# Metaformer block on one core: the opening and round 0 laid in another order, V times output weights in row tiles ahead of the first K

## The chip, the cores and the metric

The kernel runs on one core of a Trainium2 chip. The metric is the device time of one execution in microseconds (us). Three executions of the kernel before took 786.6, 787.63 and 787.77 us; the median is 787.63 us.

The engines are named as the profile names them: PE is TensorE's matmul, PEld its weight loads, DVE is VectorE, ACT is ScalarE, POOL is GpSimd, SP is SyncE, whose queue issues all the loads and stores here. SBUF is the on-chip memory, PSUM the eight banks that TensorE writes.

## The reference

x has 16 images of 128 channels by 1024 pixels. All of it is float32.

```python
x = x + conv(_ln_c(x))            # linear attention, 8 heads of 32
#   qkv = w_qkv (768 x 128) times x;  k = softmax of k over the pixels
#   context[h] = k[h] v[h]^T;  out = context^T q;  out = w_out (128 x 256) times out + b_out
t = tokens of x                   # 16 x 1024 tokens of 128
feat = mean over the images of _ln_t(t)
w = softmax(feat @ Wr + br)       # 8 experts, weights by pixel
h = relu(bn1(ln_t(t) @ W1[e] + b1[e]));  h = relu(bn2(h @ W2[e] + b2[e]))
y = h @ Wo[e] + bo[e];  t = t + sum over e of w[., e] * y
```

## The kernel before

It is written engine by engine: each engine has its own list of instructions, and semaphores tie them. The order of each list is the order of the code; nothing is reordered by a scheduler.

**Stages.** An opening loads image 0 and the weights, then 16 rounds of attention follow, one for each image, and then 128 slots of the experts (16 images by 8 experts, three layers). A bridge between rounds and slots works out the routing. Round t is the function `step(t, ...)` of each engine; `rounds` (line 206) calls it.

**A round on TensorE** (line 422): the keys K of the image (`k_half` twice, line 563, twelve products of 128x512: every operand is split into a high and a low float32r part, three products each); the head products of the image before (`heads_out`, line 498); the turn of the image three ahead into tokens (`turn_x`, line 484); eight pairs of turns of the exponentials (`turn_e`, line 583); four steps of the sum g = x times exp(k) (`add_g`, line 597); the rows of the norm's scale and shift turned (`turn_rows`, line 516). In round t the image t-1 gets its attention matrix applied (`add_m`).

**A round's data path for the next image.** The rows of 1/std that `turn_rows` makes are moved by ACT (`move_rows`), stored to DRAM by SP and loaded back spread over 128 partitions (line 348). POOL multiplies the next image by them (`scale_x`, line 1351), ACT makes its high part (`high_part`, line 844), DVE its low part (`xn_lo`, line 1062), and then K of the next round may start.

**V and the output weights.** Attention needs, for each head h, the product of V's weights of that head and the output weights of that head. Before, ACT spreads the turned output weights over four column blocks, each masked to one head's 32 rows by a mask `heads` that is loaded for this (`spread_wout`, line 865), and TensorE makes two products of 128x512 over all 128 rows (`product_by_head`, line 491). They run behind K of image 0, and ACT moves them to SBUF (`move_by_head`, line 860).

**The experts' first weights.** `spread_scales` (line 530) turns the eight columns of the batch norm's scale into rows in p_chan (PSUM banks 2 and 3), DVE multiplies W1 by them (`scale_weights`, line 1085), then `shift_weights` (line 536) makes, for each expert, minus the mean of the scaled weights over channels plus the shift column T1: two float32 products into one PSUM block, the second one with the identity. DVE adds that to W1 (line 1046). `shifts_through_wo` (line 545) sends the second norm's shift through Wo; DVE adds bo to it (`bo_full`, line 1043), and `add_g(0, 0, 0)` waits for that, because both lie in the same PSUM bank. These steps all lie in round 0.

**Opening.** TensorE turns image 0 into tokens, runs five products that keep it busy (`keep_running`), turns the output weights (line 688) and K's weights (line 693), spreads image 0's 1/std (line 697) and turns image 1 (line 700). DVE takes statistics, subtracts the mean of K's weights (`centre(2, 2, 0)`), makes their low part (line 1188), subtracts the mean of V's weights (`centre(4, 2, 1)`), and scales image 0 (`scale_first`, line 1070).

PSUM by name: p_tok is banks 0 and 1, p_chan 2 and 3, p_k 4 and 5, p_e 6, p_g 7; p_late is p_e and p_g together. K of a round goes to p_k and p_tok.

## Time and profile before

| what | value |
|---|---|
| median of three executions | 787.63 us (786.6 to 787.77) |
| the profiled execution's own time | 788.47 us |
| its span, first to last instruction | 786.7 us |
| PE busy | 765.5 us, 97% of the span |
| POOL busy | 641.7 us, 82% |
| DVE, ACT busy | 532.0 us, 438.4 us |
| mean granted TensorE clock | 0.993 |

The profiled execution lies 0.84 us (0.11%) above the median; 1.8 us of its time lie outside the span. The busy shares are averages over stages: opening, 16 rounds, a bridge, 128 slots. A busy PE is not a PE without gaps, since products overlap in the pipeline; the distance from one row's start to the next row's start says what a product costs.

### The profile page before, as it was taken

The numbers are of one execution on the slowest core, as the hardware profiler recorded it, in microseconds if no ns is written. First come the engines' busy times: TensorE is split into PE (matmuls) and PEld (weight loads), VectorE is DVE, ScalarE is ACT, GpSimd is POOL, SyncE is SP. The second block draws the span as 40 slices with busy tenths as digits, with TensorE's granted clock in tenths as the row PEclk, the third lists the DMA queues.
The fourth block names the chain that finished last, engine by engine and source line by source line (L and its number), as shares of the span: only waits on it lengthen the run. The fifth ranks groups of instructions, "written<-read, shape, count | busy, mean of one in ns | idle before, by whom it ended". The sixth has DMA issues, their size and how long they took to land.

```text
span 786.7 us, 11860 instructions
## 1 busy us (share of the span) xinstructions
PE 765.5 (97%) x3863; PEld 624.9 (79%) x3863; DVE 532.0 (68%) x907; ACT 438.4 (56%) x610; POOL 641.7 (82%) x406
## 2 busy tenths in 40 slices
PE   7999999999898999999999999999999999999998
PEld 6788888887675788888888888888888888888886
DVE  5678888889768666656666565666656666566665
ACT  4676767677754655455454554545545455454543
POOL 6357889898978498888888888888888888888874
PEclk9999999999999999999999999999999999999999
DMA  7344544445340513032130321303213031130100
GB/s 223 106 171 155 191 139 185 149 173 216 108 136 28 200 72 135 16 119 92 41 133 4 130 75 58 133 0 133 83 50 133 0 133 67 66 134 1 54 27 28
DMA packets 27264, 80.60 MB, mean 102 GB/s; under 512 B 3120, under 2 KB 8152, under 8 KB 27232
## 3 DMA queue, kind: packets, MB, share of 16 engines
q1 hardware_dynamic: 27232, 80.20, 28.8%
q8 instruction: 17, 0.28, 0.1%
q14 instruction: 15, 0.12, 0.1%
HBM read 63.13 MB, written 17.06 MB: 102 GB/s over the span
## 4 chain that ended last, share of the span: by engine, by line
PE 88%; DVE 7%; ACT 2%; issue 1%; POOL 1%; DMA 0%; POOLq 0%; DVEq 0%; SPq 0%; ACTq 0%
PE psum L615 65%; PE psum L605 6%; PE psum L579 5%; PE psum L560 3%; PE psum L593 3%; PE psum L511 1%; DVE st L1099 1%; DVE rawmax L1136 1%; PE psum L502 1%; PE psum L513 1%; PE psum L512 1%; DVE terms L1124 1%; DVE terms L1120 1%; PE psum L460 1%; DMA route_all<-in_x 0%
## 5 line engine op out<-in xcount | busy, mean ns | idle before, releaser
L1146 DVE SCALAR_TENSOR_TENSOR h_lo<-psum,h_hi 128x1024 fp32r<-128x1024 f32 x128 | 156.8, 1225 | 191.4 <-ACT h_hi L912 191.4
L912 ACT ACTIVATE h_hi<-psum 128x1024 fp32r<-128x1024 f32 x128 | 131.4, 1026 | 236.7 <-PE psum L615 236.7
L1383 POOL TENSOR_TENSOR h_lo<-w_raw,h_hi 128x1024 fp32r<-128x1024 f32 x64 | 154.6, 2418 | 40.0 <-ACT h_hi L931 40.0
L615 PE MATMUL psum<-h_hi,w_hi 128*128 128x512 f32 x382 | 119.8, 395 | 1.1 <-ACT route_all L924 1.1
L1167 DVE SCALAR_TENSOR_TENSOR w_raw<-psum,minus_t,route_all 128x1024 f32<-128x1024 f32 x93 | 118.6, 1276 | 2.3 <-POOL h_lo L1383 2.3
L615 PE MATMUL psum<-h_hi,w_lo 128*128 128x512 f32 x382 | 119.9, 395 | 0.0
L615 PE MATMUL psum<-h_lo,w_hi 128*128 128x512 f32 x382 | 118.9, 393 | 0.0
L1383 POOL TENSOR_TENSOR xn_lo<-feat_most,xn_hi 128x1024 fp32r<-128x1024 f32 x31 | 75.1, 2421 | 33.9 <-ACT xn_hi L931 33.9
L615 PEld LDWEIGHTS psum<-h_lo,w_hi 128*128 128x128 f32 x382 | 72.3, 189 | 16.6
L615 PEld LDWEIGHTS psum<-h_hi,w_hi 128*128 128x128 f32 x382 | 71.8, 189 | 16.9 <-ACT route_all L924 1.3
L615 PEld LDWEIGHTS psum<-h_hi,w_lo 128*128 128x128 f32 x382 | 72.3, 189 | 15.8
L1383 POOL TENSOR_TENSOR xn_lo<-w_raw,xn_hi 128x1024 fp32r<-128x1024 f32 x32 | 77.6, 2424 | 1.5 <-ACT xn_hi L931 1.5
L615 PE MATMUL psum<-xs_hi,w_hi 128*128 128x512 f32 x252 | 78.5, 393 | 0.0
L615 PE MATMUL psum<-xs_hi,w_lo 128*128 128x512 f32 x252 | 78.5, 393 | 0.0
L615 PE MATMUL psum<-xs_lo,w_hi 128*128 128x512 f32 x252 | 77.9, 390 | 0.0
L931 ACT CAST h_hi<-w_raw 128x1024 fp32r<-128x1024 f32 x64 | 66.6, 1041 | 0.0
L1331 POOL TENSOR_TENSOR norms<-terms,const 128x16 f32<-128x16 f32 (+1 forms) x21 | 48.5, 2309 | 10.3 <-DVE terms L1130 10.3
L615 PEld LDWEIGHTS psum<-xs_lo,w_hi 128*128 128x128 f32 x252 | 47.3, 188 | 10.8
L615 PEld LDWEIGHTS psum<-xs_hi,w_hi 128*128 128x128 f32 x252 | 47.1, 188 | 10.7 <-issue 1.0
L615 PEld LDWEIGHTS psum<-xs_hi,w_lo 128*128 128x128 f32 x252 | 47.3, 188 | 10.2
L904 ACT ACTIVATE route_all<-psum,negmax 128x1024 f32<-128x1024 f32 x32 | 35.7, 1116 | 34.5 <-DVE negmax L1139 33.6
L1136 DVE TENSOR_REDUCE rawmax<-psum 128x1 f32<-128x512 f32 x64 | 42.6, 687 | 15.6 <-PE psum L579 15.4
(220 smaller groups left out, 1474.5 us busy)
## 6 DMA issues: line engine op xcount, KB each, us to landing
rows<-rows_scratch SPq DMA_DIRECT2D x16, 1024.0 KB, 7.1
x_res<-in_x SPq DMA_DIRECT2D x16, 512.0 KB, 4.4
x_scratch<-x_res SPq DMA_DIRECT2D x16, 512.0 KB, 2.7
xs_in<-x_scratch SPq DMA_DIRECT2D x16, 512.0 KB, 5.1
x_res<-x_scratch SPq DMA_DIRECT2D x16, 512.0 KB, 3.4
out<-x_res SPq DMA_DIRECT2D x15, 512.0 KB, 2.6
w_raw<-rows_scratch SPq DMA_DIRECT2D x11, 512.0 KB, 3.8
z_early<-in_x SPq DMA_DIRECT2D x8, 512.0 KB, 3.6
```

Of the source, the lines that this page charges most:

```text
L560: mm = pe.transpose(dst[0:rows, 128 * n:128 * (n + 1)], chunk(n), ident[:])
L579: mm = pe.matmul(k_out[j][:, px], w[:, half], xs[p][:, px], start=w is wkT_hi and xs is xn_hi, stop=xs is xn_lo)
L605: mm = pe.matmul(p_g[:, 0:LATENT], x_tokens[r][:, chunk, :], ekT[:, chunk, :], start=chunk == 0, stop=chunk == CHUNKS - 1)
L615: mm = pe.matmul(dst[:, px], w[:, which, e, :], part[:, px], start=first and w is w_hi and part is hi, stop=last and part is lo, skip_grou ...
L904: nc.scalar.activation(ek[j], k_out[j], ACT.Exp, bias=negmax[:, j:j + 1], accum_out=sums[p][:, j:j + 1]).then_inc(exp_done, 1)
L912: nc.scalar.activation(h1_hi[r][:], z1[r] if src is None else src, ACT.Relu).then_inc(h1_hi_done, 1)
L931: nc.scalar.copy(h2_hi[r][:], h2w[r]).then_inc(h2_hi_done, 1)
L1136: nc.vector.tensor_reduce(rawmax[:, j, n:n + 1], k_out[j][:, BANK * n:BANK * (n + 1)], AX.X, ALU.max).then_inc(max_done, 1)
L1146: nc.vector.scalar_tensor_tensor(out=h1_lo[r][:], in0=z1[r] if src is None else src, scalar=0.0, in1=h1_hi[r][:].bitcast(F32), op0=ALU.max ...
L1167: nc.vector.scalar_tensor_tensor(out=h2w[k % RING], in0=z, scalar=minus_t2[:, e:e + 1], in1=weights, op0=ALU.max, op1=ALU.mult).then_inc(h ...
L1331: ins = nc.gpsimd.tensor_tensor(norms[:, k, RSTD, ks], terms[:, VARIANCE, ks], const[:, MINUS_HALF].rearrange("p (k n) -> p k n", k=2)[:, ...
L1383: nc.gpsimd.tensor_tensor(h2_lo[r][:], h2w[r], h2_hi[r][:].bitcast(F32), ALU.subtract).then_inc(h2_lo_done, 1)
```

## The change

It touches the opening and round 0 alone, and one load.

- **Products by head in row tiles.** The mask `heads` is no longer loaded, and `spread_wout` is gone. ACT copies the turned output weights once (`woutT`). `products_by_head` makes eight products of 128x128, each over one head's 32 rows alone, the four heads of one half to four different banks, ahead of the first K. ACT's two copies to SBUF (`move_by_head`) take two banks each, and both stand ahead of round 0.
- **Scale spread ahead of the first K.** `spread_scales(p_chan, S1)` moves there too. POOL signals S1 with one small copy more (`scale1_done`).
- **Image 1 turned earlier** on TensorE, ahead of K's weights, and copied earlier on ACT.
- **DVE centres V's weights** ahead of K's low part instead of behind it.
- **Shifts through Wo** stand right behind the first K; DVE makes `bo_full` right behind the two maxima.
- **T1 turned into the shift sum:** in `shift_weights` the product of the T1 column with the identity becomes a turn (`pe.transpose`) that comes first, and the mean is added to it. The step stands ahead of `add_g(0, 0, 0)`, and the turn of image 3 stands behind `add_g` 2.

```diff
-            sp.dma_start(heads[:], heads_in).then_inc(attn_w, 16)
...
                 if at(t, 0):
-                    pe.wait_ge(copy1_done, 2)
-                    product_by_head(0)
-                    product_by_head(1)
-                    pe.wait_ge(wk_moved, 1)
-                    pe.wait_ge(first_cols_done, 1)
-                    spread_scales(p_chan, S1)
-                    pe.wait_ge(by_head_moved, 1)
+                    pe.wait_ge(expert_w, 6 * 16)
+                    shifts_through_wo()
                     turn_rows(-1, 3, p_e)
                     turn_x(2, 2, 1)
...
                 turn_e(t, 2)
                 if at(t, 0):
-                    pe.wait_ge(expert_w, 6 * 16)
-                    shifts_through_wo()
+                    shift_weights()
                 add_g(t, r, 0)
                 turn_e(t, 3)
+                add_g(t, r, 1)
+                add_g(t, r, 2)
                 if at(t, 0):
-                    shift_weights()
                     turn_x(3, 3, 1)
-                for i in range(1, 4):
-                    add_g(t, r, i)
+                add_g(t, r, 3)
                 turn_rows(t, r, p_e)
...
+            def products_by_head():
+                for j in range(2):
+                    for h, bank in enumerate((p_tok[:, 0:BANK], p_tok[:, BANK:PIXELS], p_e, p_g)):
+                        rows_of_head = slice(HEAD_DIM * h, HEAD_DIM * (h + 1))
+                        mm = pe.matmul(bank[:, 128 * j:128 * (j + 1)], wqkv_sb[rows_of_head, 4 + j, :],
+                                       woutT[rows_of_head, 128 * j:128 * (j + 1)], start=True, stop=True)
+                mm.then_inc(by_head_done, 1)
...
                 for e in range(EXPERTS):
-                    pe.matmul(p_chan[:, 128 * e:128 * (e + 1)], minus_mean[:], w_raw[:, 0, e, :], start=True, stop=False)
-                    mm = pe.matmul(p_chan[:, 128 * e:128 * (e + 1)], cols[:, T1, e:e + 1].to_broadcast([128, 128]), ident[:],
-                                   start=False, stop=True)
+                    pe.transpose(p_chan[:, 128 * e:128 * (e + 1)], cols[:, T1, e:e + 1].to_broadcast([128, 128]), ident[:])
+                    mm = pe.matmul(p_chan[:, 128 * e:128 * (e + 1)], minus_mean[:], w_raw[:, 0, e, :], start=False, stop=True,
+                                   skip_group_check=True)
...
+                if at(t, 0) and j == 1:
+                    pe.wait_ge(by_head_moved, 1)
...
-            spread_wout(0)
+            act.wait_ge(wT_done, 1)
+            nc.scalar.copy(woutT, p_chan[:, BANK:BANK + LATENT]).then_inc(wout_turned, 1)
...
             centre(2, 2, 0).then_inc(wk_centred, 1)
+            centre(4, 2, 1).then_inc(w_centred, 1)
             dve.wait_ge(wk_hi_done, 1)
             nc.vector.tensor_tensor(wkT_lo[:], p_chan[:, 0:LATENT], wkT_hi[:].bitcast(F32), ALU.subtract).then_inc(wk_moved, 1)
-            centre(4, 2, 1).then_inc(w_centred, 1)
```

The opening on TensorE, from the turn of the output weights (wout_sb) on; route_all with in_loaded1 is image 1, norms image 0's 1/std, wqkv_sb the weights of K (line 693) or V. Before:

```order
L688 MATMUL psum<-ident,wout_sb 128x128 [waits attn_w]
L693 MATMUL psum<-ident,wqkv_sb 128x128 [waits wk_centred]
L560 MATMUL psum<-ident,norms 128x128 [waits ln_done]
L560 MATMUL psum<-ident,route_all 128x128 [waits in_loaded1]
L579 MATMUL psum<-xn_hi,wkT_hi 128x512 [waits wk_moved,copy1_done,xn0_lo_done]
```

Now:

```order
L686 MATMUL psum<-ident,wout_sb 128x128 [waits attn_w]
L556 MATMUL psum<-ident,route_all 128x128 [waits in_loaded1]
L693 MATMUL psum<-ident,wqkv_sb 128x128 [waits wk_centred]
L556 MATMUL psum<-ident,norms 128x128 [waits ln_done]
L528 MATMUL psum<-ident,cols 128x128 [waits scale1_done,wout_turned,wk_moved]
L489 MATMUL psum<-xs_in,wqkv_sb 128x128 [waits x0_scaled,w_centred,copy1_done]
L577 MATMUL psum<-xn_hi,wkT_hi 128x512 [waits wk_moved,copy1_done,xn0_lo_done]
```

The turn of image 1 moved two places up, and the spread scale (cols) and the products by head (xs_in holds woutT) stand between the spread 1/std and the first K.

Round 0 on TensorE behind the first K, up to the last step ahead of the second; t_diag is the shift that goes through Wo, the first of route_all with exp_done a turn of exponentials, route_all,xT a step of `add_g`. Before:

```order
L495 MATMUL psum<-xs_in,wqkv_sb 128x512 [waits wout_spread,w_centred,copy1_done]
L533 MATMUL psum<-ident,cols 128x128 [waits first_cols_done,wk_moved]
L522 MATMUL psum<-ident,norms 24x128 [waits ln_done,by_head_moved]
L560 MATMUL psum<-ident,z_early 128x128 [waits copy1_done,exp_done,in_loaded2]
L593 MATMUL psum<-ident,route_all 128x128 [waits rows_moved,exp_done]
L550 MATMUL psum<-w_raw,t_diag 8x128 [waits by_head_moved,t2_ready,expert_w]
L605 MATMUL psum<-route_all,xT 128x256 [waits bo_full_done,e_moved]
L593 MATMUL psum<-ident,route_all 128x128 [waits e_moved]
L540 MATMUL psum<-w_raw,minus_mean 128x128 [waits scaled]
L541 MATMUL psum<-ident,cols 128x128
L560 MATMUL psum<-ident,z_early 128x128 [waits copy1_done,exp_done,in_loaded3]
```

Now:

```order
L546 MATMUL psum<-w_raw,t_diag 8x128 [waits by_head_moved,t2_ready,expert_w]
L517 MATMUL psum<-ident,norms 24x128 [waits ln_done]
L556 MATMUL psum<-ident,z_early 128x128 [waits copy1_done,exp_done,in_loaded2]
L591 MATMUL psum<-ident,route_all 128x128 [waits rows_moved,exp_done]
L536 MATMUL psum<-ident,cols 128x128 [waits first_cols_done,scaled]
L537 MATMUL psum<-w_raw,minus_mean 128x128
L603 MATMUL psum<-route_all,xT 128x256 [waits bo_full_done,e_moved]
L591 MATMUL psum<-ident,route_all 128x128 [waits e_moved]
L603 MATMUL psum<-route_all,xT 128x256 [waits e_moved]
L556 MATMUL psum<-ident,z_early 128x128 [waits copy1_done,exp_done,in_loaded3]
```

The products by head and the spread scale left, the shift through Wo took their place, and the shift sum (cols, minus_mean) took the place of the shift through Wo.

On DVE in round 0, from the two maxima of K (rawmax, negmax) to the statistics of image 2, before:

```order
L1139 TENSOR_SCALAR negmax<-rawmax 128x1 [waits max_done]
L1078 TENSOR_REDUCE w_mean<-wqkv_sb 128x2
L1089 TENSOR_TENSOR w_raw<-w_raw,psum 128x1024 [waits bcast_done,expert_w]
L1099 BN_STATS st<-xs_in 128x6 [waits copy1_done]
L1130 TENSOR_TENSOR terms<-terms 128x8 [waits terms_done]
L1043 TENSOR_TENSOR bo_full<-psum,bo_sb 8x128 [waits wo_t2_done]
L1046 TENSOR_TENSOR w_raw<-w_raw,psum 128x1024 [waits scaled,shift_done]
```

Now:

```order
L1140 TENSOR_SCALAR negmax<-rawmax 128x1 [waits max_done]
L1035 TENSOR_TENSOR bo_full<-psum,bo_sb 8x128 [waits wo_t2_done]
L1079 TENSOR_REDUCE w_mean<-wqkv_sb 128x2
L1090 TENSOR_TENSOR w_raw<-w_raw,psum 128x1024 [waits bcast_done,expert_w]
L1100 BN_STATS st<-xs_in 128x6 [waits copy1_done]
L1131 TENSOR_TENSOR terms<-terms 128x8 [waits terms_done]
L1047 TENSOR_TENSOR w_raw<-w_raw,psum 128x1024 [waits scaled,shift_done]
```

`bo_full` moved from behind the statistics of image 2 to ahead of the centring of Q's weights.

## Rows read from the trace of the kernel before

**Rows 1.** The page's chain of work that ended last, shares by engine.

```profile
PE 88%; DVE 7%; ACT 2%; issue 1%; POOL 1%; DMA 0%; POOLq 0%; DVEq 0%; SPq 0%; ACTq 0%
```

**Rows 2.** Busy us (count) of PE, PEld, DVE, ACT, POOL; clock, DMA, by stretch.

```profile
25.46:34.80 9.34, 8.44 (x61) 7.91 (x62) 3.98 (x14) 4.01 (x6) 4.33 (x3) 1.00 0.31 117
48.14:60.77 12.63, 12.63 (x90) 10.58 (x88) 10.47 (x36) 9.93 (x19) 6.54 (x4) 1.00 0.47 169
```

**Rows 3.** Timeline of DVE in the opening: start, us, line, operation [idle before].

```profile
11.13 0.42 DVE L1188 TENSOR_TENSOR wkT_lo<-psum,wkT_hi 128x256 fp32r<-128x256 f32 x1 [0.94 <-ACT wkT_hi L939]
11.47 0.41 DVE L1078 TENSOR_REDUCE w_mean<-wqkv_sb 128x2 f32<-128x256 f32 x1
12.46 1.28 DVE L1074 TENSOR_TENSOR route_all<-route_all,psum 128x512 f32<-128x512 f32 x2
15.34 1.64 DVE L1099 BATCH_NORM_STATS2 st<-route_all 128x6 f32<-128x128 f32 x8 [0.21 <-ACT route_all L842]
```

**Rows 4.** Timeline of PE in the opening.

```profile
6.51 2.34 PE L528 MATMUL psum<-minus_mean 128*128 128x128 f32 x10
10.98 1.09 PE L560 MATMUL psum<-ident,norms 128*128 128x128 f32 x8 [0.29 <-POOL norms L1331]
14.57 0.50 PE L579 MATMUL psum<-xn_hi,wkT_hi 128*128 128x512 f32 x1 [1.63 <-DVE xn_lo L1193]
```

**Rows 5.** SP's issue of image 1, and time to landing of the three loads into route_all.

```profile
4.60 0.43 SPq L314 DMA_DIRECT2D route_all<-in_x  x1
DMA to landing us min/median/max: 3.5/3.7/5.0
```

**Rows 6.** Timeline of PE in round 0, first K's end to the second K's start.

```profile
17.46 1.88 PE L495 MATMUL psum<-xs_in,wqkv_sb 128*128 128x512 f32 x4
19.18 1.04 PE L533 MATMUL psum<-ident,cols 128*128 128x128 f32 x8
22.09 1.53 PE L593 MATMUL psum<-ident,route_all 128*128 128x128 f32 x12 [0.33 <-ACT route_all L904]
23.55 1.91 PE L550 MATMUL psum<-w_raw,t_diag 128*8 128x128 f32 x16
26.36 1.10 PE L605 MATMUL psum<-route_all,xT 128*128 128x256 f32 x4 [0.90 <-DVE bo_full L1043]
27.73 0.39 PE L540 MATMUL psum<-w_raw,minus_mean 128*128 128x128 f32 x2
27.96 0.39 PE L541 MATMUL psum<-ident,cols 128*128 128x128 f32 x2
34.80 0.48 PE L579 MATMUL psum<-xn_hi,wkT_hi 128*128 128x512 f32 x1
```

**Rows 7.** Timeline of PE: `heads_out`, eight products to 32-partition column blocks.

```profile
38.62 0.64 PE L502 MATMUL psum<-feat_most,gT 128*32 128x128 f32 x16
```

**Rows 8.** Timelines in round 0: W1 scaled (DVE); image 1 scaled (POOL), high, low part.

```profile
21.70 1.21 DVE L1089 TENSOR_TENSOR w_raw<-w_raw,psum 128x1024 f32<-128x1024 f32 x1
26.69 2.35 POOL L1355 TENSOR_TENSOR route_all<-route_all,xs_in 128x1024 f32<-128x1024 f32 x1 [7.07 <-DVE terms L1130]
29.08 1.04 ACT L848 CAST xn_hi<-route_all 128x1024 fp32r<-128x1024 f32 x1 [0.31 <-POOL route_all L1355]
32.65 1.22 DVE L1062 TENSOR_TENSOR xn_lo<-route_all,xn_hi 128x1024 fp32r<-128x1024 f32 x1
```

**Rows 9.** Timelines in round 1: POOL's power of the variance, and a low part on DVE.

```profile
44.38 1.63 POOL L1331 TENSOR_TENSOR norms<-terms,const 128x8 f32<-128x8 f32 x1
45.52 1.23 DVE L1062 TENSOR_TENSOR xn_lo<-z_early,xn_hi 128x1024 fp32r<-128x1024 f32 x1 [0.33 <-ACT xn_hi L848]
```

**Rows 10.** Timeline of PE: K of round 15, from its first product to the step behind it.

```profile
216.83 0.65 PE L579 MATMUL psum<-xn_hi,wkT_hi 128*128 128x512 f32 x1 [1.86 <-DVE xn_lo L1062]
...
221.37 0.64 PE L502 MATMUL psum<-feat_most,gT 128*32 128x128 f32 x16
```

**Rows 11.** The stretch over that K, columns as in rows 2.

```profile
217.00:220.50 3.50, 3.50 (x9) 2.73 (x10) 1.51 (x3) 0.00 (x0) 3.36 (x5) 0.51 1.01 276
```

More of the change, by code:

```diff
@@ L685, in _ @@
             keep_running(5)
-            pe.wait_ge(attn_w, 4 * 16)
+            pe.wait_ge(attn_w, 3 * 16)
             for j in range(2):
@@ L690, in _ @@
             mm.then_inc(wT_done, 1)
+            pe.wait_ge(in_loaded[1], 16)
+            turn(p_late, lambda n: x_in[1][:, 128 * n:128 * (n + 1)]).then_inc(tx_done, 1)
             pe.wait_ge(wk_centred, 1)
@@ L1032, in step @@
                 if at(t, 0):
+                    dve.wait_ge(wo_t2_done, 1)
+                    nc.vector.tensor_tensor(bo_full[:], p_g[0:EXPERTS, 256:384], bo_sb[:], ALU.add).then_inc(bo_full_done, 1)
                     centre(0, 2, 2)
@@ L1040, in step @@
                 if at(t, 0):
-                    dve.wait_ge(wo_t2_done, 1)
-                    nc.vector.tensor_tensor(bo_full[:], p_g[0:EXPERTS, 256:384], bo_sb[:], ALU.add).then_inc(bo_full_done, 1)
                     dve.wait_ge(shift_done, 1)
```

48 lines of the change are left out of this document (23 added, 25 removed).

## The prediction

> **What bounds the kernel now.** I read the chain of waits first: PE carries 88% of it [rows 1]. The busy times by stretch show where PE is not dense: round 2 is PE from end to end (12.63 of 12.63), while the rest of round 0 leaves it 0.9 of 9.34 idle [rows 2]. As the later rounds are PE after PE, what the second K gains in its start should travel to the end. So the question is one time: K of round 1 starts at 34.80 [rows 6]. I followed the timelines of PE, DVE, ACT and POOL back from there. Three links set it. In the opening PE waits 1.63 us for DVE before the first K [rows 4], and DVE itself waits 0.94 for K's high weights and centres V's weights only behind that [rows 3]. In round 0 the exponentials follow the first K's maxima. Then PE does the shift through Wo from 23.55 and stands idle 0.90 until DVE has made bo_full [rows 6].
>
> **1. The opening, -1.1.** DVE's idle 0.94 runs from 10.19 to 11.13. The centring of V's weights takes from 11.47 to 12.46, 0.99 [rows 3]; moved into the idle time it ends at about 11.2, and K's low part follows until 11.6. The scaling of image 0, at 12.46 before, can then start as soon as half of the spread 1/std is there: PE turns it from 10.98, eight in 1.09 [rows 4], so the first four are done by about 11.6. POOL's extra small copy ahead of it costs it next to nothing, since POOL was waiting there. I take 11.65, 0.8 earlier. Image 1's statistics on DVE also lose the wait of 0.21 for ACT's copy and the overlap of some 0.08 that back-to-back rows have [rows 3], because ACT now copies image 1 ahead of the two casts: 15.34 becomes about 14.25, 1.1 earlier. What hangs on them in a row (rest of the statistics, maxima, exponentials, row loads) moves by the same 1.1.
> The new wait here is PE's, for image 1, with K's weights queued behind it. Its load was issued at 4.60 and landed 5.0 later, at 9.6 (the longest of the three is the whole image, the others are halves) [rows 5]; one load less stands ahead of it now, so 9.3 to 9.6. Eight turns cost 0.11 each in the row of 10.98, but the passes of L528 before them stand 0.23 apart [rows 4], where L540's stand 0.11 apart [rows 6]: these are the two clock levels, 1.2 and 2.4 GHz. At the higher one the turn ends at 10.2 to 10.5, and K's weights, centred at 10.19, lose 0 to 0.3. At the lower one it ends at 11.4, K's weights lose 1.2, and the opening gains nothing or loses 0.2. I take no loss, since by 10.98 the higher level was there; ends: -1.1 and +0.2.
>
> **2. Products by head and scale spread leave the stretch behind the first K.** There they took 1.72 (17.46 to 19.18) and about 0.9 [rows 6]. The spread now runs from about 12.0 to 12.9, in PE's idle time before the first K. It can't be late: it needs only S1 and K's low part. The eight products follow at 12.95, when DVE has read the banks they write. Row tiles are not in this trace. The nearest row is heads_out: eight products to four column blocks, 16 passes in 0.64 [rows 7]; the other bound is 16 whole passes of 0.11, 1.8 [rows 6]. I take 0.6, by the nearer row. The first K could start at 13.75 anyway (its low part, 14.57 less 0.8); with 1.8 it starts at 14.75. Even that is covered: DVE takes up the maxima only behind image 1's statistics, at about 16.7, and needs the first half of K, 1.7 after its start. So this part is counted at nothing. If that cover were gone, 1.0. ACT's two moves of the products fall between its casts and the first exponential, where it waited before.
>
> **3. The shift through Wo leaves the stretch behind the turns, -2.8.** It now stands right behind K (16.65 to about 18.5), where PE then waits for the exponentials anyway. All six expert loads must have landed by then; nothing in the trace waits for them. Between 23.55 and 26.36 it took 1.9 and the idle 0.90 [rows 6]: 2.81 in all go. The wait does not come back elsewhere: bo_full now stands on DVE ahead of the centring, and delays the scaled W1 by 0.25. That ended at 22.91 [rows 8], so now at 22.1; PE wants it when the turns end, at 22.45.
>
> **4. The shift sum, -0.9.** Eight products with the identity, two passes each (27.73 to 27.96 is 0.23 for the two of L540) [rows 6], become eight turns of 0.11: 8 x 0.11 = 0.9. Turns and products follow each other without a gap in L593 to L605 and back. Ends: -0.9, and 0 if a turn ahead of a sum costs two passes.
>
> **5. What is late next, +0.3.** By PE alone the second K starts at 34.80 - 1.1 - 2.8 - 0.9 = 30.0. But it also needs image 1's low part. POOL's scaling names DVE as its releaser, yet DVE's statistics were done by then; it waited for the row load. It ended at 29.04, ACT's high part at 30.12 [rows 8]. Earlier by 1.1 that is 29.0, and with 1.22 on DVE the low part is there at 30.3. So K starts at 30.3: -4.5.
> DVE would make it while POOL still works on its power (about 27.95 to 29.6). In round 1 the same pair overlaps: POOL from 44.38 for 1.63, DVE's low part from 45.52 for 1.23, no longer than the 1.22 without POOL [rows 8, 9]. I add nothing.
> The Trainium skill (SBUF — State Buffer, "Who interferes with whom") says that a DVE instruction with two SBUF inputs and a GpSimd instruction that reads SBUF shut each other out for the whole instruction. By that the low part would begin at 29.6 and the sum would be 0.55 smaller, 783.9; the trace's pair disagrees for this operation.
>
> **6. Round 1, +0.2.** Image 3's statistics (1.64, as in rows 3) now lie between that low part and the maxima of the second K, so DVE reaches the maxima some 0.5 later behind K's start. Most of it falls into waits of ACT and PE that are there already; I give back 0.2.
>
> **Sum:** -1.1 - 2.8 - 0.9 + 0.3 + 0.2 = -4.3. Against the profiled execution's own 788.47 that is 784.2. It lies 0.84 above the median of the runs, 787.63, so for the median 783.3. About 0.2% (1.6 us) is what a measurement of this kernel can tell from no change.
>
> **The rivals.**
> *The opening gains nothing* (image 1's turn at 1.2 GHz, or its load late). Then PE alone gives 31.1, the low part 31.4: -3.4, and +0.2: 784.4. For it: the 0.23 passes until 8.85 [rows 4]. Against: the row of 10.98.
> *The clock stays low through the first K.* The new opening has more turns ahead of K than before. K at half clock took 4.54 in round 15 (216.83 to 221.37, clock 0.51) [rows 10, 11], half of 2.4 GHz, against 2.89 in round 0 (14.57 to 17.46) [rows 4, 6], 1.65 more. With an opening that gains nothing, the shift through Wo then ends near 21.2, the turns start 0.9 late, and -2.6 is left: 785.0. Against: by the row of 10.98 the turns stood 0.11 apart, and PE's idle times in the opening get shorter, not longer.
> *Given back in the bridge.* PE waited 1.86 before that K of round 15, and the clock fell. Two more such stretches of 1.65 would leave -1.0: 786.6, which can't be told from no change. For it: the three runs differ by 1.2. Against: nothing past round 1 is changed.
> *Slower: row tiles that neither overlap nor pipeline.* The 16 passes then run one by one ahead of the first K, and everything queues behind them. 0.6 is planned, 1.2 is covered (part 2). It becomes slower by 0.2% when they last 4.3 + 1.6 + 1.2 longer, 7.7 in all, 0.48 a pass. A pass that meets an empty array takes 0.50 [rows 4]: 16 x 0.50 = 8.0, and 789.2. Against: column blocks ran 16 passes in 0.64 [rows 7].
> *It doesn't do what it says:* the turn costs as much as the product. Then PE gives 30.9 and the time is 783.9, inside the forecast's own range.
>
> **How the numbers follow.** Forecast 0.62, opening without gain 0.15, low clock 0.06, given back 0.11, slower 0.06. Faster: 0.62 + 0.15 + 0.06 = 0.83; same 0.11; slower 0.06. The forecast's own range goes from -4.8 (parts 5 and 6 cost nothing) to -3.7 (turn as dear as a product); with 0.6 for the scatter of the runs, 782.2 to 784.5. The range reaches on to the two next cases and leaves out the last two: 781.9 to 785.6.
>
> **What would show it.** Right: the second K starts at 30 to 31, the first at 13.7 to 14.0, no idle time of PE behind bo_full, 16 passes of the products in about 0.6, and from the second K on the same distances as before. Wrong: K's weights turned later than 10.5, products above 1.8, a new wait of PE for the expert loads or of round 1 for its rows, or a later stage that is longer than before.

## The result, and the profile after

| | kernel before | changed kernel |
|---|---|---|
| median, us (20 executions each) | 787.5 (785.78 to 789.2) | 784.41 (782.59 to 786.78) |
| ratio, 95% interval | | 0.9967 (0.9958 to 0.9976) |
| profiled execution, us | 788.47 | 782.59 |
| its span, us; mean granted clock | 786.7; 0.993 | 780.8; 0.998 |

Faster, by 2.6 us with 1.9 to 3.3 as the interval (the ratio times 787.5). The forecast was 4.3, the medians lie 3.1 apart, and the one pair of profiles shows 5.9; that pair flatters the change, since the profiled execution of the changed kernel is the shortest of its 20. A second set of runs (below) gave 0.9952 (0.9935 to 0.997), 3.8 us. So the sign is settled; the size is what the experiments are about.

The timeline of PE in the changed kernel, from image 1's turn to the second K: start us, us, engine, line, operation, count [idle before <- releaser].

```profile
9.30 1.09 PE L556 MATMUL psum<-ident,route_all 128*128 128x128 f32 x8 [0.82 <-DMA route_all<-in_x]
10.23 0.38 PE L693 MATMUL psum<-ident,wqkv_sb 128*128 128x128 f32 x2
10.71 1.09 PE L556 MATMUL psum<-ident,norms 128*128 128x128 f32 x8
11.64 1.04 PE L528 MATMUL psum<-ident,cols 128*128 128x128 f32 x8
12.83 0.73 PE L489 MATMUL psum<-xs_in,wqkv_sb 32*128 32x128 f32 x16 [0.16 <-DVE route_all L1075]
13.52 0.50 PE L577 MATMUL psum<-xn_hi,wkT_hi 128*128 128x512 f32 x1
...
16.51 1.92 PE L546 MATMUL psum<-w_raw,t_diag 128*8 128x128 f32 x16
18.35 0.28 PE L517 MATMUL psum<-ident,norms 128*24 128x128 f32 x1
...
20.75 1.53 PE L591 MATMUL psum<-ident,route_all 128*128 128x128 f32 x12 [0.34 <-ACT route_all L903]
22.11 0.27 PE L536 MATMUL psum<-ident,cols 128*128 128x128 f32 x1
22.22 0.39 PE L537 MATMUL psum<-w_raw,minus_mean 128*128 128x128 f32 x2
22.44 0.27 PE L536 MATMUL psum<-ident,cols 128*128 128x128 f32 x1
...
24.77 1.03 PE L603 MATMUL psum<-route_all,xT 128*128 128x256 f32 x4
...
30.19 0.50 PE L577 MATMUL psum<-xn_hi,wkT_hi 128*128 128x512 f32 x1 [0.38 <-DVE xn_lo L1063]
```

Read beside [rows 4, 6]: the idle time of 1.63 ahead of the first K is gone and filled by the spread scales and the 16 passes; the shift through Wo (16.51) stands where PE waited for the exponentials; nothing waits for bo_full, and `add_g` at 24.77 follows the shift sum without a gap. The sum of turn and product takes 0.33 a pair (22.11 to 22.44) where two products took 0.45 (27.73 [rows 6] to 28.18). What ends last is now the low part on DVE, 0.38 behind PE. The next pair's first product, timeline of PE in the kernel before:

```profile
28.18 0.39 PE L540 MATMUL psum<-w_raw,minus_mean 128*128 128x128 f32 x2
```

The other engines' rows that answer to [rows 3, 8], timelines of the same kernel:

```profile
11.05 0.42 DVE L1190 TENSOR_TENSOR wkT_lo<-psum,wkT_hi 128x256 fp32r<-128x256 f32 x1 [0.27 <-ACT wkT_hi L939]
11.40 1.28 DVE L1075 TENSOR_TENSOR route_all<-route_all,psum 128x512 f32<-128x512 f32 x2
14.00 1.64 DVE L1100 BATCH_NORM_STATS2 st<-route_all 128x6 f32<-128x128 f32 x8
19.14 0.34 ACT L877 ACTIVATE rows_out<-psum,row_bias 24x128 f32<-24x128 f32 x1
20.54 1.21 DVE L1090 TENSOR_TENSOR w_raw<-w_raw,psum 128x1024 f32<-128x1024 f32 x1
25.43 2.37 POOL L1357 TENSOR_TENSOR route_all<-route_all,xs_in 128x1024 f32<-128x1024 f32 x1 [7.16 <-issue]
27.75 1.64 POOL L1333 TENSOR_TENSOR norms<-terms,const 128x8 f32<-128x8 f32 x1
27.83 1.05 ACT L853 CAST xn_hi<-route_all 128x1024 fp32r<-128x1024 f32 x1 [0.72 <-POOL route_all L1357]
28.91 1.23 DVE L1063 TENSOR_TENSOR xn_lo<-route_all,xn_hi 128x1024 fp32r<-128x1024 f32 x1 [2.72 <-ACT xn_hi L853]
```

And the stretches that answer to [rows 2] (PE, PEld, DVE, ACT, POOL busy; clock; DMA), the same work in both kernels:

```profile
21.49:30.19 8.70, 8.32 (x61) 7.44 (x58) 5.13 (x19) 5.50 (x12) 3.96 (x2) 1.00 0.58 182
43.57:56.18 12.61, 12.61 (x89) 10.56 (x88) 10.42 (x36) 9.93 (x19) 6.50 (x4) 1.00 0.47 169
```

Round 2 is PE from end to end again and as long as it was (12.61 and 12.63). The second K stands at 30.19 instead of 34.80, K of round 2 at 43.57 instead of 48.14: the start is handed on, 4.61 and 4.57.

### The profile page after: what moved, and what is told of

The parts are those of the page before. It is cut to its first block, busy times and chain, and to the rows that moved or that the text cites. A ratio compares the mean times of both kernels' runs of the same rounds, so it can differ in the third digit from the quotient of the medians.

```text
span 780.8 us, 11860 instructions
## 1 busy us (share of the span) xinstructions
PE 760.0 (97%) x3867; PEld 620.9 (80%) x3867; DVE 531.4 (68%) x907; ACT 436.7 (56%) x603; POOL 641.6 (82%) x407
## 4 chain that ended last, share of the span: by engine, by line
PE 87%; DVE 7%; issue 2%; ACT 1%; POOL 1%; DMA 1%; SPq 0%; POOLq 0%; DVEq 0%; ACTq 0%
PE psum L613 65%; PE psum L603 6%; PE psum L577 5%; PE psum L556 3%; PE psum L591 3%; DVE rawmax L1137 1%; DVE st L1100 1%; PE psum L506 1%; DVE terms L1121 1%; PE psum L497 1%; PE psum L508 1%; PE psum L507 1%; DMA route_all<-in_x 1%; PE psum L454 1%; DVE xn_lo L1063 1%
## 5 line engine op out<-in xcount | busy, mean ns | idle before, releaser
L893 ACT ACTIVATE route_all<-psum,norms 128x256 f32<-128x256 f32 x128 | 50.3, 480 | 2.8 <-PE psum L591 2.6
```

The costliest lines, as they stand in the source:

```text
L893: ins = nc.scalar.activation(ekT[:, chunk, :], e_out[i][:, LATENT * n:LATENT * (n + 1)], ACT.Identity, scale=norms[:, (r + 2) % 4, RSTD, 0 ...
```

## The experiments

Twelve kernels ran: e1 to e8 first, e10 to e12 when these had left a part open, e13 last. They ran in four sets (e1 to e4, e5 to e8, e10 to e12, e13), not all on one chip, and each set ran the kernel before too, with medians of 787.1 to 787.6. The brackets below give the ratio to those runs. Where versions of different sets are compared, the difference of their ratios is given beside that of the medians, with what the two intervals leave uncertain.

For each the table gives the instants of its one profile: the start of image 1's statistics on DVE (st<-route_all), the first and the second K, K of round 15, the end of the span, and where the granted clock stood at its lower level (1.2 of 2.4 GHz): O in the opening, R in a round, B in the bridge behind round 15, with the number of such stretches.

| kernel | statistics | first K | second K | K of round 15 | span | lower clock | median us |
|---|---|---|---|---|---|---|---|
| before | 15.34 | 14.57 | 34.80 | 216.83 | 786.7 | 3 B | 787.5 |
| e1 before again | 14.67 | 13.88 | 34.13 | 216.14 | 784.6 | O, 2 B | 787.28 |
| e3 before, filled | 15.20 | 14.44 | 34.66 | 216.58 | 783.9 | none | 786.09 |
| e11 before, opening filled too | 14.87 | 14.10 | 34.34 | 217.05 | 785.4 | 1 B | 786.48 |
| changed | 14.00 | 13.52 | 30.19 | 211.99 | 780.8 | 1 B | 784.41 |
| e2 changed again | 14.38 | 13.90 | 30.41 | 212.48 | 782.7 | 3 B | 784.25 |
| e4 changed, filled | 15.28 | 15.42 | 31.52 | 213.21 | 781.8 | O, 1 B | 783.61 |
| e10 changed, opening filled too | 14.10 | 13.63 | 30.41 | 214.18 | 782.0 | none | 784.9 |
| e13 e4 with early rows | 14.20 | 13.72 | 30.50 | 217.26 | 785.0 | 1 R | 786.43 |
| e5 T1 as a product | 15.29 | 15.37 | 32.24 | 215.28 | 785.4 | O, 3 B | 785.48 |
| e6 Wo's shift back | 14.24 | 13.76 | 33.76 | 215.36 | 785.4 | 1 R, 3 B | 786.54 |
| e7 opening back | 15.32 | 16.00 | 32.31 | 214.35 | 784.6 | O, 3 B | 786.04 |
| e8 products three times | 14.21 | 14.60 | 31.05 | 213.60 | 782.2 | 2 B | 785.04 |
| e12 image 1 behind the norms | 14.61 | 15.29 | 31.52 | 214.91 | 782.6 | none | 784.69 |

**e1 and e2: both kernels again, unchanged.**

> The kernel before, unchanged, once more, for the granted clock of each of its runs. Theory (the change makes the way to the second K 4.2 to 4.6 us shorter in every run; what is left of that in a pair of runs depends on how many half-clock stretches each has in the bridge behind round 15): runs at 0.991 to 0.998, and the shorter run is the one with the higher mean clock, about 1.3 to 1.7 us for 0.002. Rival (a part of the gain is given back late in the program, at any clock): the clock explains nothing of the scatter.

> The changed kernel, unchanged. Theory: at equal mean clock 4.2 to 4.6 us below the kernel before; a profile of it whose clock is lower than that of the first one (0.998) has more half-clock stretches in the bridge and the same second K (30.2) and the same distance from there to the K of round 15. Rival: at equal clock only 3 us below, and a profile shows a stage behind the second K that is longer than before.

Medians 787.28 (ratio to the kernel before's own runs 1.0, 0.9989 to 1.001) and 784.25 (0.9952, 0.9935 to 0.997). In e2 the second K stands at 30.41 and the K of round 15 182.07 behind it, as the theory said, with three low stretches in the bridge instead of one. But the clock does not sort the runs as it should have: at a mean clock of 0.993 the 18 runs of the kernel before in this comparison have a mean of 787.4, and four of e2 785.1, only 2.4 apart. That is what e2's rival said; its other half, a stage behind the second K that is longer, is not in the profile. e1 shows why a mean clock says too little: it matters where a low stretch falls. Its low stretch lies in the opening, over the norms and image 1's turn:

```profile
10.41 1.47 PE L560 MATMUL psum<-ident,norms 128*128 128x128 f32 x8 [0.41 <-POOL norms L1331]
11.67 1.91 PE L560 MATMUL psum<-ident,route_all 128*128 128x128 f32 x8
13.88 0.72 PE L579 MATMUL psum<-xn_hi,wkT_hi 128*128 128x512 f32 x1 [0.29 <-DVE xn_lo L1193]
```

Image 1's turn took 1.91 where it took 1.04 at the higher level, and it cost nothing: it ended inside the idle time ahead of the first K, which shrank from 1.63 [rows 4] to 0.29. This second K, 34.13, is the earliest of the four profiles of the old order.

**e3 and e4: the bridge kept busy.** In both kernels, in four waits of PE in the bridge:

```diff
                 turn_rows(t, r, p_e)
+                if at(t, IMAGES - 2):
+                    fill(p_tok, 7)
+
+            def fill(dst, count):
+
+                for _ in range(count):
+                    pe.matmul(dst[:, 0:128], minus_mean[:], minus_mean[:], start=True, stop=True)
 ...
             half_layer1(p_k, 1, 1).then_inc(l1_done, 1)
+            fill(p_chan, 4)
 ...
             half_layer2(1).then_inc(l2_done, 1)
+            fill(p_e, 10)
 ...
             layer1_into(p_k, 2)
+            fill(p_chan, 4)
```

> The kernel before with 25 products of 128x128 of which nobody reads the result, in four waits of PE in the bridge (7 behind the turned rows of the last image but one, 4 ahead of the wait for the moved outputs, 10 ahead of the residual of the last image, 4 ahead of the turn of the features). They last about 0.11 to 0.23 each, 3 to 5 us in all, inside waits of 1.2 to 2.9. Theory: the number of half-clock stretches in the bridge falls from three, to one or none, and the time falls by 1.5 to 4 us. Rival (the clock falls for another reason than PE's waits): the same time within 0.5, or longer where a filler outlasts its wait.

> The changed kernel with the same 25 products in the same four waits. Theory: with the clock's share gone from both, it is 4.2 to 4.6 us below the kernel before with the fillers, with a narrower scatter than the two without, and 1 to 3 below the changed kernel. Rival (given back late, at any clock): only 3 us below the other filled one.

e3 786.09 (0.9987, 0.9978 to 0.9995, against the kernel before), with a profile that has no low stretch:

```profile
core 0: 783.9 us, clock 1.000
```

PE's wait ahead of the residual fell from 2.87 to 0.63. The gain, 1.0 us, is less than the 1.5 to 4 expected. e4 is 783.61 (0.9953, 0.9933 to 0.9972), no clear step from 784.25, and its seven runs scatter as before (781.1 to 786.91), not less as expected. The two filled kernels are 2.5 apart (2.7 by the ratios, uncertain by 1.7), nearer to the rival's 3 than to 4.2 to 4.6: that the bridge's clock is the cause of the shortfall is not borne out. What the theory gets right can be read from the table, from the K of round 15 to the end of the span: 567.3 to 567.8 in e3, e10, e13 and e12 (none), 568.4 to 568.8 in e11, the changed kernel, e4, e1 and e8 (one or two), 569.9 to 570.2 in the five profiles with three. The bridge costs the same in either order; it depends on how many low stretches a run happens to meet, 2.5 us from none to three.

e4's own profile shows the other half. Image 1 landed late, and the clock fell behind that wait; timeline of PE and, last, DVE's statistics of image 1; then two stretches (PE busy first, clock behind POOL):

```profile
10.11 1.09 PE L563 MATMUL psum<-ident,route_all 128*128 128x128 f32 x8 [1.77 <-DMA route_all<-in_x]
11.34 1.91 PE L563 MATMUL psum<-ident,norms 128*128 128x128 f32 x8
13.05 1.78 PE L535 MATMUL psum<-ident,cols 128*128 128x128 f32 x8
15.42 0.50 PE L584 MATMUL psum<-xn_hi,wkT_hi 128*128 128x512 f32 x1
15.28 1.64 DVE L1110 BATCH_NORM_STATS2 st<-route_all 128x6 f32<-128x128 f32 x8
```

```profile
8.00:11.40 3.40, 1.63 (x13) 1.40 (x14) 2.33 (x10) 0.37 (x1) 3.09 (x8) 0.96 1.11 311
11.50:14.70 3.20, 3.20 (x17) 3.06 (x15) 2.43 (x5) 2.52 (x4) 2.81 (x7) 0.52 1.15 316
```

PE was busy 1.63 of 3.40 while it waited for image 1, then worked without a gap at 0.52. The norms and the scales took 1.91 and 1.78 instead of 1.09 and 1.04, and the first K came at 15.42, 1.9 later than in the first profile of the changed kernel. Here the second K is late too, 31.52 against 30.41 in e2, where in e1 the fall was free. The rows show the way: K's weights are turned behind image 1 now (11.04, 10.63 in e2), DVE scales image 0 behind them and the norms, and so image 1's statistics begin at 15.28 where e2 has 14.38. Some 0.4 of that is the later load (10.11 against 9.70), the rest comes behind the lower clock.

**e5: T1 into its sum as a product again.**

```diff
-                    pe.transpose(p_chan[:, 128 * e:128 * (e + 1)], cols[:, T1, e:e + 1].to_broadcast([128, 128]), ident[:])
-                    mm = pe.matmul(p_chan[:, 128 * e:128 * (e + 1)], minus_mean[:], w_raw[:, 0, e, :], start=False, stop=True,
-                                   skip_group_check=True)
+                    pe.matmul(p_chan[:, 128 * e:128 * (e + 1)], cols[:, T1, e:e + 1].to_broadcast([128, 128]), ident[:],
+                              start=True, stop=False)
+                    mm = pe.matmul(p_chan[:, 128 * e:128 * (e + 1)], minus_mean[:], w_raw[:, 0, e, :], start=False, stop=True)
```

> The changed kernel with one thing undone: the shift T1 comes into its sum by a product with the identity again (two passes) and not by a turn. Theory: the shift sum lasts 0.9 longer than its 2.66 (22.11 to 24.77); the second K is bound by the low part on DVE (30.19) and not by PE alone, so it starts 0.5 to 0.8 later, about 30.8, and the time is 0.5 to 0.8 longer. Rival (a turn ahead of a sum costs two passes anyway): same sum, same time.

785.48 us (0.9972, 0.9962 to 0.9982), 1.1 above the changed kernel's 784.41 by the medians and 0.4 by the ratios, uncertain by 1.1: the runs alone don't show the step. Timeline of PE: turns of the exponentials, first pass of the sum, first `add_g`, second K.

```profile
22.04 1.53 PE L591 MATMUL psum<-ident,route_all 128*128 128x128 f32 x12 [0.33 <-ACT route_all L903]
23.41 0.39 PE L536 MATMUL psum<-ident,cols 128*128 128x128 f32 x2
26.98 1.03 PE L603 MATMUL psum<-route_all,xT 128*128 128x256 f32 x4
32.24 0.47 PE L577 MATMUL psum<-xn_hi,wkT_hi 128*128 128x512 f32 x1 [0.22 <-ACT route_all L847]
```

The sum takes 3.57 (23.41 to 26.98) instead of 2.66: 0.91, as the working had it. From the start of the turns to the second K it is 10.20 against 9.44 (20.75 to 30.19), 0.76 more, because some of PE's 0.9 lies under DVE's low part; from image 1's statistics it is 16.95, in the five profiles of the changed order 16.03 to 16.31. That is the expected 0.5 to 0.8, and the rival (same sum) falls. The second K itself is at 32.24 and not at 30.8, because in this profile a lower clock fell on the opening.

**e6: the shift through Wo back behind the turns.** bo_full goes back behind DVE's statistics, and `turn_rows` waits for ACT's second move in its place, since they share a PSUM bank.

```diff
                 if at(t, 0):
-                    pe.wait_ge(expert_w, 6 * 16)
-                    shifts_through_wo()
+                    pe.wait_ge(by_head_moved, 2)
                     turn_rows(-1, 3, p_e)
 ...
                 turn_e(t, 2)
                 if at(t, 0):
+                    pe.wait_ge(expert_w, 6 * 16)
+                    shifts_through_wo()
                     shift_weights()
 ...
```

> The changed kernel with the shift through Wo put back behind the turns of image 0, ahead of the shift sum, and bo_full back behind DVE's statistics. Theory: it takes 1.9 there, and PE's idle time behind bo_full comes back with up to 0.9: second K 2.0 to 2.8 later, 32.2 to 33.0, and as much in the time. Rival (the place behind the first K is not free: its 1.9 delays turn_x and the turns there): the turns of image 0 start earlier by a part of 1.9 and the second K is less than 1.5 later.

786.54 us (0.9989, 0.9974 to 1.0004): 2.1 above the changed kernel, 1.7 by the ratios, uncertain by 1.4. Timeline of PE behind the first K:

```profile
18.66 0.27 PE L518 MATMUL psum<-ident,norms 128*24 128x128 f32 x1 [1.82 <-POOL norms L1334]
...
20.98 2.82 PE L592 MATMUL psum<-ident,route_all 128*128 128x128 f32 x12 [0.33 <-ACT route_all L904]
23.73 2.12 PE L547 MATMUL psum<-w_raw,t_diag 128*8 128x128 f32 x16
...
33.76 0.47 PE L578 MATMUL psum<-xn_hi,wkT_hi 128*128 128x512 f32 x1 [0.22 <-ACT route_all L848]
```

PE now idles 1.82 where the shift stood, which shows that its new place was free. Taken out of there, it costs its 2.12 on the path (1.9 in the other profiles; its start fell into the lower clock). The turns do not start earlier (20.98 against 20.75), so the rival falls. The idle time on bo_full does not come back: here the shift sum stands between the shift and `add_g`, and covers it. The turns ran at the lower clock in this profile, 2.82 instead of 1.53, behind that idle time; with these 1.3 and the 2.12 most of the 3.6 at the second K is accounted for. Without the lower clock some 2 of it would be left, the low end of the expected 2.0 to 2.8.

**e7: the opening's order back.** Image 1 turned behind norms and scales, copied by ACT behind its casts, V's weights centred behind K's low weights.

```diff
-            pe.wait_ge(in_loaded[1], 16)
-            turn(p_late, lambda n: x_in[1][:, 128 * n:128 * (n + 1)]).then_inc(tx_done, 1)
             pe.wait_ge(wk_centred, 1)
 ...
                           first, first + 4).then_inc(r0_spread, 1)
+            pe.wait_ge(in_loaded[1], 16)
+            turn(p_late, lambda n: x_in[1][:, 128 * n:128 * (n + 1)]).then_inc(tx_done, 1)
             pe.wait_ge(wk_moved, 1)
 ...
```

> The changed kernel with the opening's order undone: image 1 turned behind the norms and the spread scale, ACT's copy of image 1 behind its casts, and V's weights centred behind K's low weights on DVE. Theory (part 1): the first K 0.8 to 1.1 later than 13.52, the second K 1.1 later, 31.3, and 1.1 longer. Rival (the opening gains nothing): second K and time within 0.3.

786.04 us (0.9984, 0.997 to 0.9998), 1.6 above the changed kernel, 1.3 by the ratios, uncertain by 1.3; the rival (within 0.3) is unlikely by this and not excluded. In the profile the first K is at 16.00 and the second at 32.31, and the lower clock has its share in both: norms and image 1's turn took 1.97 and 1.85 instead of 1.09 and 1.04. Without these 1.7 the first K would be at 14.3, 0.8 behind 13.52.

**e8: the eight products issued three times.**

```diff
-                for j in range(2):
+                for j in list(range(2)) * 3:
                     for h, bank in enumerate((p_tok[:, 0:BANK], p_tok[:, BANK:PIXELS], p_e, p_g)):
```

> The changed kernel with the eight products of V's and the output weights issued three times over ahead of the first K, into the same banks (48 passes in place of 16; the result is the same). Theory (row tiles that overlap, 0.045 a pass, behind a cover of 1.2): the products last 2.2 in place of 0.73, the first K starts 1.3 to 1.5 later, and the second K 0 to 0.4 later. Rival (passes one by one, 0.11 or more, or no cover): first K 3.5 later, or the second K later by as much as the first.

785.04 us (0.9969, 0.9957 to 0.9981). Timelines of PE and of ACT:

```profile
13.05 1.62 PE L489 MATMUL psum<-xs_in,wqkv_sb 32*128 32x128 f32 x48 [0.16 <-DVE route_all L1075]
...
19.41 0.28 PE L517 MATMUL psum<-ident,norms 128*24 128x128 f32 x1
19.73 0.36 ACT L877 ACTIVATE rows_out<-psum,row_bias 24x128 f32<-24x128 f32 x1 [0.27 <-PE psum L517]
```

48 passes take 1.62 and 16 take 0.73, so 32 more cost 0.89, 0.028 each: cheaper than the 0.045 expected, and far from the 0.48 from which the slower rival would have decided. The cover is smaller than said: first K to the start of the turns is 6.63 here (14.60 to 21.23) and 7.23 in the changed kernel, so 0.6 of the 0.89 is hidden there; the second K is 0.6 to 0.9 later than in the two plain profiles, and not 0 to 0.4. The median is 0.6 above, 0.2 by the ratios, uncertain by 1.2. The rows tell why the cover is short. DVE takes up the maxima at 16.69, where K's first half (14.60 and 1.7) is ready at 16.3, as the working had it. But between its two exponentials ACT copies rows that PE turns behind the shift through Wo (L517), and there ACT now waits 0.27; in the changed kernel those rows were ready half a us before ACT came to them at 19.14 (18.35 and 0.28).

**e10 and e11: the opening kept busy too.** e4 and e3 with one line more, behind the turned output weights (8 passes; in e11 ahead of the wait for K's weights):

```diff
             mm.then_inc(wT_done, 1)
+            keep_running(4)
             pe.wait_ge(in_loaded[1], 16)
```

> The changed kernel with the 25 unread products in the bridge and 8 more passes of them in the opening, where PE waits for image 1 (0.8 to 2.1 us idle behind the turned output weights in the five profiles of the changed order). Theory (the rest of the gain is lost in the opening: where PE idles 1.8 or more there, the clock falls at about 11 and the norms, the scales and the first K are late by 1.2 to 1.9): no profile with a low stretch between 11 and 15, first K at 13.5 to 13.9 if image 1 lands by 9.7, and a median 0.7 to 1.5 below the 783.61 of the same kernel without the 8 passes. Rival (image 1's landing, 9.3 to 10.1, sets the first K at either clock): same time within 0.4.

> The control: the kernel before with the 25 products in the bridge and the same 8 passes in its opening, behind the turned output weights, where it waits 0.7 to 1.1 for K's weights. Theory: the kernel before has its wait of 1.63 ahead of the first K to take up a low stretch, so the passes change it by less than 0.4 against the 786.09 without them, and the changed kernel with them is 3.5 to 4.6 below. Rival: the two stay 2.5 apart.

e10 784.9 (0.9977, 0.9964 to 0.9991), e11 786.48 (0.9992, 0.9982 to 1.0002). e10's profile has no low stretch and its first K at 13.63, as expected, and yet its median is 1.3 above e4's, not 0.7 to 1.5 below. By the ratios it is 1.9 above, uncertain by 1.9. The two kernels are 1.6 apart (1.2 by the ratios, uncertain by 1.3), neither the 3.5 to 4.6 of the theory nor the rival's 2.5. The second theory falls too: the opening's clock alone does not hold what is missing. e10's profile says where its time went: its second K is at 30.41, but K of round 15 comes 183.77 behind that, where the changed kernel has 181.80; 1.7 of the difference lie at K of rounds 13 and 14. POOL waited for a row load in round 12, 1.89 where the changed kernel has 0.91:

```profile
179.12 2.39 POOL L1368 TENSOR_TENSOR route_all<-route_all,w_raw 128x1024 f32<-128x1024 f32 x1 [1.89 <-DMA w_raw<-rows_scratch]
```

**e12: image 1 turned behind the norms.** e10 with PE's turn and ACT's copy of image 1 as in e7; V's weights stay centred early.

```diff
-            pe.wait_ge(in_loaded[1], 16)
-            turn(p_late, lambda n: x_in[1][:, 128 * n:128 * (n + 1)]).then_inc(tx_done, 1)
             pe.wait_ge(wk_centred, 1)
 ...
                           first, first + 4).then_inc(r0_spread, 1)
+            pe.wait_ge(in_loaded[1], 16)
+            turn(p_late, lambda n: x_in[1][:, 128 * n:128 * (n + 1)]).then_inc(tx_done, 1)
 ...
-            copy_x(1, 1, p_late)
             act.wait_ge(x0_scaled, 1)
 ...
+            copy_x(1, 1, p_late)
             move_by_head(0)
```

> The changed kernel with all the unread products, and with image 1 turned behind the norms again (ACT copies it behind its casts), so that K's weights and the norms no longer stand behind a load; V's weights are centred early as in the changed kernel. Theory (clock, not the load): the same as with image 1 ahead, or 0.1 to 0.4 longer, because the statistics of image 1 start later. Rival (the load): K's weights are turned at 10.2 in every run, and the time is 0.4 to 0.8 shorter.

784.69 (0.9978, 0.9965 to 0.9992), e10's time within what is uncertain. In its profile the first K is 1.66 later than e10's and the second 1.11, without any low clock, so here the order with image 1 ahead was the better one. The statistics are 0.5 later than e10's, and the rest comes by the way seen in e8: the first K is late, and ACT waits 0.56 for the rows behind it. K's weights are turned at 9.38 here and no longer behind the load, but the rival's gain of 0.4 to 0.8 is not there; the medians don't tell the two orders apart.

**e13: the 1 MB load of rows earlier**, in e4.

```diff
                 q = 1 - p
+                if at(t, IMAGES - 4):
+                    sp.wait_ge(rows_stored[0], stored_count(4, 0))
+                    load_rows(0)
                 store_rows(t, p)
 ...
-                    load_rows(0)
                     sp.dma_start(xs_in[0][:], x1_dram[0]).then_inc(xs_loaded[0], 16)
```

> The changed kernel with the 25 unread products in the bridge, and with the first 1 MB load of rows for the second norm issued 4 to 5 us earlier, ahead of the store of rows of round 12 and not right behind the row load of round 13. Theory (what the profiles leave open of the gain is a transfer: in four of the nine profiles of the changed order, and in one of four of the order before, POOL waits 1.3 to 1.9 for the row load of round 13, which shares its queues with the 1 MB load issued 0.5 behind it, and K of round 14 or 15 comes 0.5 to 1.7 later): POOL waits less than 0.6 there, the second K and K of round 15 stand 181.6 to 182.1 apart, no run above 786, and the median is 0.5 to 1.2 below the 783.61 and 784.9 of the two kernels with the products in the bridge. Rival (the load is no part of the scatter): the median lies between those two.

786.43 us (0.9981, 0.9966 to 0.9996): a miss. Its median is 1.5 above e10's and 2.8 above e4's (by the ratios 0.3 and 2.2, uncertain by 1.6 and 1.9), and not below either; seven of twelve runs lie above 786. SP's issues, and POOL's row, in round 12:

```profile
171.04 0.40 SPq L326 DMA_DIRECT2D rows<-rows_scratch  x1
174.12 0.34 SPq L333 DMA_DIRECT2D rows_scratch<-rows_out  x1
177.60 0.34 SPq L350 DMA_DIRECT2D w_raw<-rows_scratch  x1
182.24 2.36 POOL L1369 TENSOR_TENSOR route_all<-route_all,w_raw 128x1024 f32<-128x1024 f32 x1 [3.32 <-DMA w_raw<-rows_scratch]
```

Between the store of the 12 KB of rows and the load that waits for it lie 3.48; in e10 it was 1.36 (172.44 to 173.80), as in the changed kernel, so there it was the load itself that landed late. The 1 MB load stands ahead of the small store now, which is on the path, and no longer behind the load that follows it. K of round 13 came 16.5 behind K of round 12, 12.65 in the changed kernel: that is what a late row costs, and moving the load forward did not prevent it. That the 1 MB load is to blame is likely and not shown: in the same profile store and load lie 3.13 apart in round 4 as well (70.15 to 73.28), with no such load near, and K of round 5 comes 14.3 behind K of round 4, 12.7 in the changed kernel. The rows come late now and then, whatever the edit.

No version that ran beats the changed kernel by more than is uncertain; e4 comes nearest.

## Why the prediction was right, and where its size was off

Direction and mechanism were right; one term, the opening's, came out at little more than half of its size. Against the changed kernel's first profile the sum is nearly exact (second K at 30.19, 30.3 forecast), and that is in part luck: this is the shortest of 20 runs, with the earliest statistics and second K of all profiles. The runs make it 2.6 to 3.8 us where 4.3 was said. Averages over the profiles of either order split this. Old order: four profiles. Changed order: five (changed, e2, e4, e10, e13, whose edits don't touch what lies between image 1's statistics and the second K).

| term | forecast | four and five profiles |
|---|---|---|
| image 1's statistics begin | -1.1 (part 1) | 15.02 to 14.39: -0.6 |
| from there to the second K | -3.4 (parts 3 to 5) | 19.46 to 16.21: -3.25 |
| second K to K of round 15 | +0.2 (part 6) | 182.2 to 182.3 (without e13): +0.2 |
| bridge and slots | 0 | same at equal count of low stretches |

The second K follows the statistics, not the first K: from them to it lie 19.46 or 19.47 in each profile of the old order and 16.03 to 16.31 in the five of the new. The first K moved by 0.2 only in the mean (14.25 to 14.04), because part 2 puts work ahead of it.

- **Part 1 (opening, -1.1) is the step that failed.** Its term measured -0.6. It was worked out from one profile, whose statistics, at 15.34, are the latest of the four of its order (from 14.67); in the changed order they began between 14.00 and 15.28, as wide a range as the bounds it gave (-1.1 and +0.2). Ahead of the late ones stand image 1's landing, behind which K's weights now wait (image 1's turn starts at 9.2 to 10.1 in the eight profiles that have it ahead), and the lower clock behind that wait (e4, e5). The term should have been set near the middle of its bounds. The order itself is still worth having: put back without a low clock (e12 against e10), the statistics come 0.5 later and the second K 1.1. The working also took passes 0.23 apart for the lower clock level; the granted clock on record for those (6.51 to 8.85) is 1.00, so that this stretch was at the lower level is not shown.
- **Part 2 (counted at nothing)** held in the first profile: the products took 0.73 (0.6 said) and the scales 1.04. But the cover of 1.2 was 0.6 (e8). The working counted the way over the maxima alone. The other way, by the shift through Wo, the turned rows and ACT's copy of them, is shorter of cover, and part 3 itself had put the shift there: the two parts share one cover.
- **Part 3 (-2.8)** holds: PE waits 1.82 there when the shift is taken away, and 2.12 come back on the path (e6). That the idle 0.90 would return with it was wrong; the order of the shift sum had removed it separately.
- **Part 4 (-0.9)** holds: 0.91 in the sum, 0.76 of it at the second K.
- **Part 5**: the low part is what ends last, by 0.38 in the profile (0.3 said) and 0.39 to 0.46 in e4, e7, e8, e10, e12 and e13; in e2, e5 and e6 ACT's copy of image 3 was 0.22 late instead. DVE made it from 28.91 in 1.23 while POOL worked on its power from 27.75 for 1.64, as [rows 8, 9] had it. The Trainium skill (SBUF — State Buffer, "Who interferes with whom") would have had DVE wait for POOL's instruction to end; the rows don't agree for this operation of 128x8 elements. For POOL's work of 128x1024 they do: in round 14 of the kernel before, a low part that starts beside it takes 2.75. Timelines of POOL and DVE there:

```profile
213.34 2.36 POOL L1377 TENSOR_TENSOR xs_lo<-xs_in,xs_hi 128x1024 fp32r<-128x1024 f32 x1
214.02 2.75 DVE L1062 TENSOR_TENSOR xn_lo<-z_early,xn_hi 128x1024 fp32r<-128x1024 f32 x1
```

- **Part 6 (+0.2)**: second K to K of round 2 is 13.38 against 13.34, so nearly nothing in round 1 itself.
- **The rivals.** The low clock through the first K, given 0.06, did not come as it was put: the low stretch of e4, e5 and e7 was over when the first K started, and its first product took 0.50 as before. A low stretch ahead of the first K is real, and with the late load it cost 1.1 at the second K in e4. "Opening gains nothing" named 784.4, the measured median, but the averages lie between it (second K 31.4) and the forecast (30.3): 30.6. Given back in the bridge: the bridge swings by 2.5 with the clock, but in both orders. The slower rival's 789.2 belongs to products of 7.7; with its 8.0 the sum gives 789.5.

**What stays open.** The table's terms add up to -3.7, with profiles that scatter by about 1 each; the two comparisons gave -2.6 and -3.8, and the medians of the filled pairs -2.5 (e4 less e3) and -1.6 (e10 less e11). The clock of each run explains a part. Of the changed kernel's first 20 runs five stood at a mean clock of 0.991, with a mean of 786.7, and the other 15 have 784.2; the profiles at 0.991 (e5, e6, e7) have a low stretch ahead of the bridge beside three in it. But without any low stretch (clock 1.000) the five such runs of e4 and e10 have a mean of 783.1 and the fifteen of e3 and e11 786.0, 2.9 apart, so the clock is not all. A late row load in round 12 was seen in e5, e8, e10 and e13 of the changed order (POOL waits 1.3 to 3.3 there, and 1.70 in e12 too, put down to ACT; 0.9 where it is not late) and only in e11 of the old; whether the changed order meets it more often, or these are too few profiles, the runs don't settle. No run kept these loads from colliding.

## What to carry to other kernels

Price an edit of the opening from several profiles, not one: here the first K of the same order stood anywhere within 1.9 us, and image 1's statistics within 1.3. Find the instant that the critical start follows (here the statistics, not the first K) before splitting a gain into terms. An order that puts the critical chain behind a load takes over the load's scatter. A cover has to be counted on every way that leads to the critical start: two edits that are each free can share one. Work that must run somewhere (the shift through Wo) belongs in a wait that comes every time, and the proof is the idle time that appears when it is taken away.

## What was not expected of the hardware

- Products over 32 rows each, in row tiles, take 0.028 us a pass when 32 more are added (0.73 for 16, 1.62 for 48), a quarter of the 0.11 of a full 128x128 pass at the same clock.
- A turn and a product into the same PSUM block follow each other without a gap, 0.33 for three passes.
- From the store of 12 KB of rows to the load that waits for it lie 1.36 us in e10's round 12, and 3.13 and 3.48 in two rounds of e13, one of them with a 1 MB load issued 3.1 ahead of the store.
- The granted clock of the opening is no property of the kernel: the same order showed the lower level between 11 and 15 us in some profiles and not in others. In e4 and e5, where it fell, PE had waited 1.77 and 2.06 for image 1 right ahead of it; in e6 it waited 1.61 there and the clock stayed. That the wait is the cause is likely and not shown.
